# Sparse attention in a six-stage decoder: the channel-swapped rotary projections made from the plain ones by a permutation product

## The chip, the cores and the metric

The kernel runs on one core of a Trainium2 chip, in one launch. The metric is the device time of a launch in microseconds, as the median of several runs. All times in tables and rows are microseconds unless marked ns.

## The reference, cut to what matters

The program is a two-layer decoder on x of shape 4 x 1024 x 256, with six stages, each followed by a residual sum and a layer norm: a recurrent attention, a context mixture, a quantised feed-forward, a sparse attention, a slot attention and a ternary feed-forward. The change lies in the fourth, the sparse attention:

```python
def _rope(x, hd):                       # hd = 16
    xh = x.reshape(b, s, d // hd, hd)
    inv = 1.0 / 10000.0 ** (jnp.arange(hd // 2) * 2.0 / hd)
    ang = jnp.arange(s)[:, None] * inv[None, :]
    cos, sin = jnp.cos(ang)[None, :, None, :], jnp.sin(ang)[None, :, None, :]
    x1, x2 = (xh[..., 0::2], xh[..., 1::2])
    out = jnp.stack([x1 * cos - x2 * sin, x1 * sin + x2 * cos], axis=-1)
    return out.reshape(b, s, d)
q = _rope(x @ Wq, HD)
k = _rope(x @ Wk, HD)
v = x @ Wv
# then: compressed keys and values, two selected blocks of the batch, a window of 64,
# three softmaxes, a gate softmax(x @ Wg + bg) over the three, and out @ Wo + bo
```

So each rotated channel is the plain projection times cosine plus the projection of its pair channel times a signed sine. The kernel calls the second one swapped: channel index xor 1.

## The kernel before, in words

`sparse_attention` (from L1109) holds the whole activation xf channel-major in SBUF: 128 partitions, C = 2 chunks of 128 channels, 4096 tokens. It loops over the batches b = 0 to 3 (B = 4, S = 1024 tokens each), with one hardware loop written out on each engine. Batches don't overlap. Engines meet through counting semaphores only, and each engine works strictly in the order of its own program. One batch goes like this:

1. Projections (TensorE, L1243 to L1253). Eight steps r: which = r // 4 (queries, then keys), m the half of the output channels, t the half of the tokens (W = 512). A step makes two products of 128 x 512 in float32, each summed over the two input chunks: with wq or wk into bank 0, with the column-swapped copy wqs or wks into bank 1 of S_ (even r) or T_ (odd r), two PSUM tensors. In the trace S_ is nsa_scores and T_ is nsa_turned, and one float32 matmul of the source leaves two MATMUL records.
2. Rotation (VectorE, L1517 to L1527). For each step: t1 = bank 0 times cos (L1523, semaphore ropec), t2 = bank 1 times sin (L1524, ropes), the sum into qT or kr (L1527, roped). TensorE may write the banks of step r again when ropes has counted step r - 2. Behind step 7 VectorE makes qsum and the compressed keys (L1532 to L1540), in float32 over 1024 tokens.
3. ScalarE (L1384 to L1392) first copies the batch's x to xb (L1386, semaphore x_copied), which the value projections read. Then it splits the keys by head parity into keo: for each of the four key steps two ACTIVATEs (L1392), each after the roped count of that step.
4. Value and gate projections (TensorE L1260), eight tiles of 128 tokens, banks 2 and 3 of S_ in turn, from the third tile on held by ScalarE's copies out of them (L1396, L1397, semaphore v_moved). These copies stand behind the key splits in ScalarE's program.
5. Selection: TensorE's small importance product L1267 needs qsum_done and kc_added of VectorE and stands behind the value projections; then key transposes (L1275), the top two blocks, the compressed values (L1284) and selected keys (L1290).
6. The loop over the eight query tiles, software-pipelined in slots by `schedule`: scores, softmax, weighting, output product and residual sum. Its order isn't touched.

The loads of the stage's weights are issued by `issue_loads` (L1213 to L1215) on SyncE's queue during the layer norm ahead of it. `lay_out` prepares the arrays on the host and isn't in the metric.

## Time and profile before

| | |
|---|---|
| median of 3 runs | 5046.97 (5043.43 to 5052.5) |
| the profiled execution, its own time | 5045.22 |
| its span in the trace | 5043.4 |
| granted TensorE clock, mean share of full | 0.845 |
| sparse attention in the span | about 2161 to 3151, of which the four batches' phases ahead of the query loop take about 60 each |

Engines: PE is TensorE's matmul, PEld its weight load, DVE VectorE, ACT ScalarE, POOL GpSimd, SPq the DMA queue of SyncE. A row of a view by time gives the start, the length, the engine, the line, what is written from what is read, the count of merged instructions and, in brackets, the idle time before it with what released it. Ends of matmuls are modelled and overlap the next one's start, so their rate is read from starts.

### The profile page before, as it was taken

The page shows a single profiled execution, that of the slowest core. Times are in us where ns is not written, and L with a number is a line of the kernel's source. Part 1 is how long each engine was busy: PE and PEld are TensorE (multiplying, and loading weights), DVE is VectorE, ACT ScalarE, POOL GpSimd, SP SyncE. Part 2 cuts the span into 40 slices and gives each one's busy share as a digit, 9 for nine tenths or more (in the row PEclk, how much of TensorE's full clock was granted, in tenths as well). Part 3 has the DMA queues.
Part 4 walks back from the last instruction along what each step waited for, and adds up shares of the span by engine and source line. Part 5 has one row for each costly group of instructions (what it writes and reads, how often), then busy time and mean ns, then how long its engine had stood idle before and what let it go on. Part 6 is the DMA issues. An engine that isn't in the chain of part 4 may idle for free. (4 is left out here: it accounts for less than half of the span.)

```text
span 5043.4 us, 56974 instructions
## 1 busy us (share of the span) xinstructions
PE 4105.5 (81%) x16590; PEld 2429.5 (48%) x16606; DVE 2881.6 (57%) x6509; ACT 1924.4 (38%) x4079; POOL 509.6 (10%) x655
## 2 busy tenths in 40 slices
PE   6566666666666467789898989899989999999999
PEld 3344455444445343457575757333334444444443
DVE  4999999999999948857474757333341000000001
ACT  5344444444444127735353535545542111111112
POOL 1121111121111111010000000111110000000000
PEclk7676666666666569989797989899999999999999
DMA  0000000000000010000000000000011000000000
GB/s 19 6 8 9 7 8 9 7 8 9 7 8 8 5 44 26 24 10 0 1 0 1 0 1 0 22 0 0 0 42 50 0 0 0 0 0 0 0 0 34
DMA packets 41575, 47.66 MB, mean 9 GB/s; under 512 B 5794, under 2 KB 34004, under 8 KB 40355
## 3 DMA queue, kind: packets, MB, share of 16 engines
q1 hardware_dynamic: 39264, 44.31, 2.6%
q0 software_dynamic: 1024, 0.28, 0.2%
q8 instruction: 76, 1.25, 0.1%
q10 hardware_dynamic: 1088, 0.84, 0.1%
q14 instruction: 123, 0.98, 0.1%
HBM read 36.47 MB, written 8.39 MB: 9 GB/s over the span
## 5 line engine op out<-in xcount | busy, mean ns | idle before, releaser
L416 DVE SCALAR_TENSOR_TENSOR all_x<-ffn_bank,ffn_row_scales,all_x 128x512 f32 (+1 forms) x16 | 12.0, 751 | 972.7 <-PE ffn_bank L372 972.7
L351 PE MATMUL ffn_bank<-ffn_hidden_a,ffn_h 128*128 128x512 f32 x1024 | 440.8, 592 | 0.0
L363 PE MATMUL ffn_bank<-ffn_hidden_b,ffn_h 128*128 128x512 f32 x1024 | 440.8, 592 | 0.0
L2449 DVE TENSOR_TENSOR mesa_far_products<-mesa_far_products 128x128 f32<-128x128 f32 (+22 forms) x656 | 402.9, 614 | 3.3
L2441 DVE TENSOR_TENSOR mesa_far_products<-mesa_U 128x1760 f32<-128x1760 f32 (+3 forms) x224 | 401.7, 1793 | 0.0
L363 PEld LDWEIGHTS ffn_bank<-ffn_hidden_b,ffn_h 128*128 128x128 f32 x1024 | 194.6, 190 | 244.9 <-issue 244.9
L351 PEld LDWEIGHTS ffn_bank<-ffn_hidden_a,ffn_h 128*128 128x128 f32 x1024 | 194.6, 190 | 244.9 <-issue 243.0
L1591 DVE TENSOR_REDUCE nsa_top<-nsa_scores 128x4 f32<-128x256 f32 (+2 forms) x384 | 181.9, 529 | 200.3 <-PE nsa_scores L1310 200.3
L1890 PE MATMUL mesa_bank<-mesa_identity,mesa_k_beta 128*128 128x128 f32 x64 | 21.0, 430 | 273.5 <-ACT mesa_solution L2040 273.5
L1932 PE MATMUL mesa_bank<-mesa_v,mesa_weights 128*128 128x16 f32 x1024 | 183.3, 321 | 73.3 <-DVE mesa_weights L2378 55.3
L1881 PE MATMUL mesa_bank<-mesa_kk,all_x 128*128 128x136 f32 x1024 | 206.5, 363 | 43.5 <-issue 35.8
L1932 PEld LDWEIGHTS mesa_bank<-mesa_v,mesa_weights 128*128 128x128 f32 x1024 | 181.1, 269 | 109.1 <-DVE mesa_weights L2378 82.5
L1865 PE MATMUL mesa_bank<-mesa_log_f_upto,mesa_after 128*128 128x512 f32 x256 | 224.9, 977 | 4.7 <-ACT all_x L2092 4.4
L1881 PEld LDWEIGHTS mesa_bank<-mesa_kk,all_x 128*128 128x128 f32 x1024 | 187.4, 262 | 63.0 <-issue 61.1
L1949 PE MATMUL mesa_bank<-mesa_identity,mesa_o_normed 128*128 128x128 f32 x64 | 22.0, 448 | 235.0 <-POOL mesa_o_normed L2268 235.0
L2092 ACT ACTIVATE all_x<-mesa_bank 128x512 f32<-128x512 f32 x128 | 76.0, 597 | 356.5 <-DVE mesa_weights L2378 324.8
L1340 PE MATMUL nsa_out<-nsa_v_comp_before_tile,nsa_probT 128*128 128x34 f32 x1024 | 203.6, 282 | 2.9 <-ACT nsa_prob_selT L1428 2.9
L1341 PE MATMUL nsa_out<-nsa_v_tile,nsa_probT 128*128 128x34 f32 x1024 | 204.1, 283 | 0.0
L389 ACT ACTIVATE ffn_hidden_b<-ffn_bank,ffn_row_scales 128x512 f32<-128x512 f32 x64 | 44.0, 687 | 398.8 <-PE ffn_bank L351 398.8
L394 ACT ACTIVATE ffn_hidden_a<-ffn_bank,ffn_row_scales 128x512 f32<-128x512 f32 x64 | 44.0, 687 | 395.5 <-PE ffn_bank L363 395.5
L2102 ACT COPY mesa_A<-mesa_bank 128x272 f32<-128x272 f32 x256 | 162.5, 635 | 74.9 <-PE mesa_bank L1881 71.0
L570 PE MATMUL slot_bank<-slot_slots,slot_whhT 128*128 (+1 forms) x384 | 186.8, 624 | 0.0
(454 smaller groups left out, 8639.0 us busy)
## 6 DMA issues: line engine op xcount, KB each, us to landing
mesa_x_chunk<-in_x SPq DMA_DIRECT2D x32, 128.0 KB, 2.5
mesa_x_residual<-in_x SPq DMA_DIRECT2D x32, 128.0 KB, 2.6
x_out<-mesa_wo_out SPq DMA_DIRECT2D x32, 128.0 KB, 2.2
all_x<-x_out SPq DMA_DIRECT2D x8, 512.0 KB, 7.8
ffn_h<-in_h1T SPq DMA_DIRECT2D x1, 4096.0 KB, 16.6
ffn_h<-in_h2T SPq DMA_DIRECT2D x1, 4096.0 KB, 25.7
x_out<-all_x SPq DMA_DIRECT2D x8, 512.0 KB, 3.0
nsa_mask_float<-in_nsa_mask SPq DMA_DIRECT2D x8, 136.0 KB, 2.1
```

What stands on the lines that cost most here:

```text
L351: mm = pe.matmul(ps[4 + m % 2][:], h1[:, c, m * P:(m + 1) * P], ha[:, c, :], start=c == 0, stop=c == CI - 1)
L363: mm = pe.matmul(ps[4 + m % 2][:], h2[:, c, m * P:(m + 1) * P], hb[:, c, :], start=c == 0, stop=c == CI - 1)
L570: mm = pe.matmul(bank[q][:], whhT[:, c, rows[g]], cur[:, c, x], start=c == 0, stop=stop and c == C - 1)
L1340: pe_.matmul(out, pT[:, c % 2, 0, q], vcp_t[:, u, h, :], start=True, stop=False)
L1341: pe_.matmul(out, pT[:, c % 2, 1, q], v_t[:, u, h, :], start=False, stop=True)
L1591: dve.tensor_reduce(mx[:, u, r, :], S_[:, :, cols], AX.X, ALU.max).then_inc(s["max_done"], 1)
L1865: pe.matmul(bk[d % 2][:], after[:], grouped(lfU[:], d), start=True, stop=False)
L1881: mm = pe.matmul(bk[2 + k % 2][:, e * TRI:(e + 1) * TRI], dec[:, u, q, d, j, :], kk[:, head(d, j), :], start=True, stop=True)
L1932: mm = pe.matmul(bk[7][:, h * DH:(h + 1) * DH], pm[:, d % 2, j * L:(j + 1) * L], vs[:, u, q, h * DH:(h + 1) * DH], start=d == 0 and j == 0 ...
L2102: act.copy(AY[:, u, 0:TRI, q * H + h0:q * H + h0 + 2].rearrange("p m e -> p e m"), src).then_inc(s["a_moved"], 1)
L2441: a = step(dve.tensor_tensor(far_p[:, 0:rows * size, :].rearrange("p (i j) s -> p i j s", i=rows), U[:, 0:rows, r:DH + 1, :], U[:, r, 0:ro ...
L2449: a = step(dve.tensor_tensor(far_p[:, 0:half * size, :], far_p[:, 0:half * size, :], far_p[:, (left - half) * size:left * size, :], ALU.add))
```

## The change

The two column-swapped weight arrays go. A 128 x 128 permutation (index xor 1) takes their place, as a fifth, smaller array `swap`. Per step, TensorE makes the plain product into bank 0; ScalarE copies it to a new SBUF tile `raw` (two buffers); TensorE multiplies `raw` by the permutation into bank 1. VectorE's cosine product reads `raw`, its sine product bank 1. TensorE's order is projected(0), projected(1), swapped(0), projected(2), swapped(1) and so on to projected(7), swapped(6), swapped(7). ScalarE's copy of x to xb is cut into two, behind its copies 1 and 3, and its key splits now follow all eight copies.

```diff
--- before.py
+++ after.py
@@ -1125,8 +1125,9 @@
     OW = 3 * G * VA
     NEG = -1e30
     st = Stage(nc, "nsa")
-    names_w = ("wq", "wqs", "wk", "wks", "wo")
-    w = {n: st.sb(n, [P, C, D]) for n in names_w}
+    names_w = ("wq", "wk", "wo", "swap")
+    w = {n: st.sb(n, [P, P] if n == "swap" else [P, C, D]) for n in names_w}
+    raw = st.sb("rope_raw", [P, 2, W])
     wvg, bg = st.sb("wv_and_wg", [P, C, D + 3]), st.sb("bg", [P, 3])
     bo = st.sb("bo", [P, C])
     cos, sin = st.sb("cos", [P, S]), st.sb("sin", [P, S])
@@ -1188,7 +1189,7 @@
              "selk_mm selk_moved kc_split g_logit g_top g_shift g_exp g_sum g_inv gate_done vsel_done vcs_moved tile_copied scores_done "
              "max_done clamp_done shifted exp_done turned pT_moved pv_done o_moved den_done rden_done rg_done weighted two_done att_done att_turned "
              "attT_moved wo_done x_added peT_w pe_sum pew0 ones_set carrier").split()
-    s = {n: st.sem(n) for n in names}
+    s = {n: st.sem(n) for n in names + ["raw_kept", "swap_mm"]}
 
     def head(g, j):
 
@@ -1240,19 +1241,31 @@
                     return xf[:, c, bass.ds(b * S + at, n)]
 
                 pe_.wait_ge(s["shifted"], ONE + 3 * NQ * NG * b)
-                for r in range(8):
+                def projected(r):
                     which, m, t = r // 4, (r // 2) % 2, r % 2
                     if r == 1:
                         pe_.wait_ge(s["pT_moved"], ONE + 3 * NQ * NG * b)
                     if r >= 2:
+                        pe_.wait_ge(s["raw_kept"], ONE + b * 8 + r - 1)
+                    for c in range(C):
+                        mm = pe_.matmul((T_ if r % 2 else S_)[:, 0, :], w[("wq", "wk")[which]][:, c, m * P:(m + 1) * P],
+                                        x(c, t * W, W), start=c == 0, stop=c == C - 1)
+                    mm.then_inc(s["rope_mm"], 1)
+
+                def swapped(r):
+                    pe_.wait_ge(s["raw_kept"], ONE + b * 8 + r + 1)
+                    if r >= 2:
                         pe_.wait_ge(s["ropes"], ONE + b * 8 + r - 1)
-                    for k, name in enumerate((("wq", "wqs"), ("wk", "wks"))[which]):
-                        for c in range(C):
-                            mm = pe_.matmul((T_ if r % 2 else S_)[:, k, :], w[name][:, c, m * P:(m + 1) * P],
-                                            x(c, t * W, W), start=c == 0, stop=c == C - 1)
-                    mm.then_inc(s["rope_mm"], 1)
-
-                pe_.wait_ge(s["x_copied"], ONE + b + 1)
+                    pe_.matmul((T_ if r % 2 else S_)[:, 1, :], w["swap"][:], raw[:, r % 2, :], start=True, stop=True) \
+                        .then_inc(s["swap_mm"], 1)
+
+                for r in range(9):
+                    if r < 8:
+                        projected(r)
+                    if r >= 1:
+                        swapped(r - 1)
+
+                pe_.wait_ge(s["x_copied"], ONE + C * (b + 1))
                 for i in range(NQ):
                     if i >= 2:
                         pe_.wait_ge(s["v_moved"], ONE + b * 2 * NQ + 2 * (i - 1))
@@ -1382,8 +1395,17 @@
             act.wait_ge(s["here"], ONE + 16 * len(loads))
             act.wait_ge(s["consts"], ONE + 8)
             with act.Fori(0, B) as b:
-                act.wait_ge(s["v_mm"], ONE + b * NQ)
-                act.copy(xb[:], xf[:, :, bass.ts(b, S)]).then_inc(s["x_copied"], 1)
+                for r in range(8):
+                    act.wait_ge(s["rope_mm"], ONE + b * 8 + r + 1)
+                    if r >= 2:
+                        act.wait_ge(s["swap_mm"], ONE + b * 8 + r - 1)
+                        act.wait_ge(s["ropec"], ONE + b * 8 + r - 1)
+                    act.copy(raw[:, r % 2, :], (T_ if r % 2 else S_)[:, 0, :]).then_inc(s["raw_kept"], 1)
+                    if r == 1:
+                        act.wait_ge(s["v_mm"], ONE + b * NQ)
+                        act.copy(xb[:, 0, :], xf[:, 0, bass.ts(b, S)]).then_inc(s["x_copied"], 1)
+                    if r == 3:
+                        act.copy(xb[:, 1, :], xf[:, 1, bass.ts(b, S)]).then_inc(s["x_copied"], 1)
                 for r in range(4):
                     m, t = r // 2, r % 2
                     x = slice(t * W, (t + 1) * W)
@@ -1518,9 +1540,10 @@
                     which, m, t = r // 4, (r // 2) % 2, r % 2
                     x = slice(t * W, (t + 1) * W)
                     src = T_ if r % 2 else S_
-                    dve.wait_ge(s["rope_mm"], ONE + b * 8 + r + 1)
+                    dve.wait_ge(s["raw_kept"], ONE + b * 8 + r + 1)
                     dve.wait_ge(s["roped"], ONE + b * 8 + max(r - 1, 0))
-                    dve.tensor_tensor(t1[:, r % 2, :], src[:, 0, :], cos[:, x], ALU.mult).then_inc(s["ropec"], 1)
+                    dve.tensor_tensor(t1[:, r % 2, :], raw[:, r % 2, :], cos[:, x], ALU.mult).then_inc(s["ropec"], 1)
+                    dve.wait_ge(s["swap_mm"], ONE + b * 8 + r + 1)
                     dve.tensor_tensor(t2[:, r % 2, :], src[:, 1, :], sin[:, x], ALU.mult).then_inc(s["ropes"], 1)
                     dve.wait_ge(s["ropes"], ONE + b * 8 + r + 1)
                     dve.wait_ge(s["ropec"], ONE + b * 8 + r + 1)
@@ -2626,8 +2649,7 @@
 
         h = 8 * (np.arange(16) // 8) + 2 * (np.arange(16) % 4) + np.arange(16) // 4 % 2
         io["nsa_wo"] = rows_in_chunks(n["L1_attn_Wo"].reshape(16, 16, D)[h].reshape(D, D))
-        swapped = np.arange(D) ^ 1
-        io["nsa_wqs"], io["nsa_wks"] = io["nsa_wq"][:, :, swapped], io["nsa_wk"][:, :, swapped]
+        io["nsa_swap"] = np.eye(P, dtype=np.float32)[np.arange(P) ^ 1]
         io["nsa_bg"] = np.ascontiguousarray(np.broadcast_to(n["L1_attn_bg"], (P, 3)))
         io["nsa_bo"] = np.ascontiguousarray(columns(n["L1_attn_bo"]))
         io["nsa_wk_comp"] = np.ascontiguousarray(np.broadcast_to(n["L1_attn_wk_comp"], (P, 16)))
```

## Rows read from the trace of the kernel before

**Rows 1.** The page's busy times: engine, busy time, share of span, instructions

```profile
PE 4105.5 (81%) x16590; PEld 2429.5 (48%) x16606; DVE 2881.6 (57%) x6509; ACT 1924.4 (38%) x4079; POOL 509.6 (10%) x655
```

**Rows 2.** By time, TensorE: batch starts; last, batch 3's ninth record

```profile
2165.72 3.78 PE L1251 MATMUL nsa_scores<-all_x,nsa_wq 128*128 x4 [7.95 <-POOL nsa_v_selected L1467]
...
2416.92 3.67 PE L1251 MATMUL nsa_scores<-all_x,nsa_wq 128*128 x4 [1.72 <-issue]
...
2667.11 3.78 PE L1251 MATMUL nsa_scores<-all_x,nsa_wq 128*128 x4 [2.17 <-issue]
...
2913.69 3.78 PE L1251 MATMUL nsa_scores<-all_x,nsa_wq 128*128 x4 [1.65 <-issue]
...
2919.69 1.88 PE L1251 MATMUL nsa_turned<-all_x,nsa_wq 128*128 x4
```

**Rows 3.** By time, batch 0: steps 2 and 7, then VectorE and ScalarE

```profile
2175.38 1.88 PE L1251 MATMUL nsa_scores<-all_x,nsa_wq 128*128 x4
...
2192.55 1.88 PE L1251 MATMUL nsa_turned<-all_x,nsa_wk 128*128 x4
2194.26 1.88 PE L1251 MATMUL nsa_turned<-all_x,nsa_wks 128*128 x4
...
2195.98 1.92 PE L1260 MATMUL nsa_scores<-nsa_wv_and_wg,nsa_x_row 128*128 128x259 f32 x8
2196.18 0.69 DVE L1523 TENSOR_TENSOR nsa_rope_cos<-nsa_turned,nsa_cos 128x512 f32<-128x512 f32 x1 [1.42 <-PE nsa_turned L1251]
2196.79 0.68 DVE L1524 TENSOR_TENSOR nsa_rope_sin<-nsa_turned,nsa_sin 128x512 f32<-128x512 f32 x1
2197.51 0.69 DVE L1527 TENSOR_TENSOR nsa_kT<-nsa_rope_cos,nsa_rope_sin 128x512 f32<-128x512 f32 x1
2198.23 1.33 ACT L1392 ACTIVATE nsa_k_even_odd<-nsa_kT,nsa_head_parity 128x512 f32<-128x512 f32 x2 [2.10 <-DVE nsa_kT L1527]
2199.47 0.35 ACT L1396 COPY nsa_v<-nsa_scores 128x256 f32<-128x256 f32 x1
```

**Rows 4.** By time, batches 0 and 1: value projections, L1267, L1284

```profile
2199.94 5.52 PE L1260 MATMUL nsa_scores<-nsa_wv_and_wg,nsa_x_row 128*128 128x259 f32 x24 [2.04 <-ACT nsa_gate_logit L1397]
...
2206.24 0.38 PE L1267 MATMUL nsa_scores<-nsa_k_comp,nsa_q_sum 128*1 128x64 f32 x4 [0.78 <-DVE nsa_k_comp L1540]
...
2212.11 5.38 PE L1284 MATMUL nsa_scores<-nsa_v,nsa_comp_and_selected 128*128 128x256 f32 x16 [1.83 <-DVE nsa_comp_and_selected L1562]
...
2450.12 7.20 PE L1260 MATMUL nsa_scores<-nsa_wv_and_wg,nsa_x_row 128*128 128x259 f32 x24 [2.04 <-ACT nsa_gate_logit L1397]
...
2457.26 0.39 PE L1267 MATMUL nsa_scores<-nsa_k_comp,nsa_q_sum 128*1 128x64 f32 x4
...
2463.13 3.69 PE L1284 MATMUL nsa_scores<-nsa_v,nsa_comp_and_selected 128*128 128x256 f32 x16 [1.83 <-DVE nsa_comp_and_selected L1562]
```

**Rows 5.** Groups by line and form: count, busy us, mean ns, idle before

```profile
L1426 ACT COPY nsa_probT<-nsa_turned 128x512 f32<-128x512 f32 x256 | 138.5, 589 | 44.7 <-PE nsa_turned L1321 44.7
...
L1527 DVE TENSOR_TENSOR nsa_kT<-nsa_rope_cos,nsa_rope_sin 128x512 f32<-128x512 f32 x16 | 11.1, 692 | 0.6
...
L1523 DVE TENSOR_TENSOR nsa_rope_cos<-nsa_turned,nsa_cos 128x512 f32<-128x512 f32 x16 | 11.1, 691 | 22.3 <-PE nsa_turned L1251 22.3
...
L1386 ACT COPY nsa_x_row<-all_x 128x2048 f32 x4 | 7.6, 1898 | 7.0 <-POOL nsa_v_selected L1467 6.5 <-issue 0.5
```

**Rows 6.** View by time, batch 0's end: TensorE behind a ScalarE copy

```profile
2412.70 0.37 ACT L1439 COPY nsa_attentionT<-nsa_turned 128x256 f32<-128x256 f32 x1 [4.33 <-PE nsa_turned L1349]
2413.12 2.07 PE L1356 MATMUL nsa_out<-nsa_attentionT,nsa_wo 128*128 128x128 f32 x8 [0.46 <-ACT nsa_attentionT L1439]
```

**Rows 7.** The tile nsa_wqs: its load; duration ns min/median/max, first and last start

```profile
L1215 SPq DMA_DIRECT2D nsa_wqs<-in_nsa_wqs x1: 426/426/426, 2131.6 to 2131.6; - x1
...
DMA to landing us min/median/max: 3.5/3.5/3.5
```

**Rows 8.** Windows, query loops of batches 0, 3: busy per engine, clock, DMA, GB/s

```profile
2226.00:2416.90 190.90, 178.88 (x1357) 140.10 (x1356) 124.19 (x312) 93.33 (x169) 13.98 (x30) 0.89 0.00 1
...
2974.00:3150.00 176.00, 167.89 (x1346) 131.93 (x1346) 121.87 (x305) 90.92 (x167) 13.98 (x30) 0.96 0.00 1
```

## Prediction: the working, the rivals and the numbers

> **What bounds the kernel now.** I read the page's busy times first [rows 1]: TensorE is busy 81% of the whole program, but the change touches one stage of six, so the share decides nothing. The chain of waits at the end of the page covers the last layer norm alone and says nothing of this stage. So the views by time decide. The starts of the first projection matmul of each batch, 2165.72, 2416.92, 2667.11 and 2913.69 us [rows 2], cut the sparse stage into four batches of about 250 us. Within a batch the engines do one phase after another: eight projection steps, the value projections, the selection, then the loop over query tiles.
>
> In the projection phase the reader is to look at the starts of the matmul groups [rows 3]. A group "x4" is one product over both chunks: each float32 matmul of the source leaves two records. Groups start 1.716 us apart without an idle gap, and from 2175.38 to 2195.98 there are twelve such groups, 48 records in 20.60 us, so 0.4292 us a record. A step r is two groups, 3.43 us. VectorE does two products and a sum per step (starts at +0.20, +0.81 and +1.52 us after the end of the step's matmuls) and then waits 1.42 us for TensorE. ScalarE has nothing to do for most of it: it waits 2.10 us between pairs of key splits. So the steps are bound by TensorE's rate, with VectorE 41% idle.
>
> Behind the last step two chains run side by side [rows 4]. VectorE reduces and ends with L1540; the importance product L1267 needs that. TensorE and ScalarE do the value projections: the first two tiles at once, then TensorE waits 2.04 us until ScalarE is through with its splits and frees a bank. In batch 0, and alike in 2 and 3, L1267 still waits 0.78 us for VectorE; in batch 1 the 24 records took 7.20 us instead of 5.52 (the granted clock was low for part of them) and L1267 followed them without any wait for VectorE.
>
> **What is removed, added, moved.** Of each batch's 64 projection records (8 steps x 8), the change removes the 32 against wqs and wks and adds 8 matmuls against the permutation, 16 records of the same 128x128 by 128x512 float32 shape. Net 16 records: 16 x 0.4292 = 6.87 us a batch, 27.5 us over four. At the start of a batch TensorE runs at its lower level for a while: in batch 3 the first eight records take 6.00 us, until 2919.69, where eight at full clock take 3.43 [rows 2]. It is a stretch of time, not a set of records, so I count each removed record at the full-clock price. If the removed ones were cold ones, the gain would be larger; I give that nothing.
>
> *The copies.* ScalarE gets eight copies PSUM to SBUF of 128x512. The same form is L1426, 0.589 us [rows 5], so 4.7 us a batch. Is it beside other work? In the new order TensorE does projected(r+1), 1.716 us, between projected(r) and swapped(r), and swapped(r-1), 0.858 us, before that. A reader of PSUM starts 0.20 us after the next group's start [rows 3], and TensorE follows ScalarE's end by 0.05 us (copy of L1439 ends 2413.07, next matmul 2413.12) [rows 6]. So a copy is usable 0.20 + 0.59 + 0.05 = 0.84 us behind its projection and has 2.57 us of cover: it costs nothing. Only the last has a shorter cover, swapped(6) alone, 0.858 us against 0.84: nothing to 0.2 us a batch (0.19 being an exposed weight load). I take 0. Without cover each copy would cost its 0.84 us.
>
> *The x_row copy*, 1.90 us in one piece [rows 5], becomes two halves of about 1 us behind copies 1 and 3. Copies are due every 2.575 us (six records) and 0.59 + 1.0 fits. Nobody waits: the value projections come four steps later. Cost nothing.
>
> *VectorE.* The cosine product now reads SBUF. No row has that product from SBUF, but L1527 reads two SBUF operands of the same size in 0.692 us against 0.691 us from PSUM [rows 5]: no change. VectorE's step stays at 0.61 + 0.72 + 0.61 to 0.72, so 1.94 to 2.05 us; a wait between the first two can make the 0.61 a 0.72 too, 2.16 us. All are under 2.575, so TensorE stays the bound. The Trainium skill (VectorE: DVE Perf Modes, the section on the TRN2 errata) charges a VectorE operation with a PSUM source 62 cycles more than one from SBUF. By that each cosine product would become an estimated 0.065 us shorter, and as only step 7's lies on the path, 0.26 us in the whole sum; this trace disagrees, with 0.691 and 0.692 us.
>
> *The tail of the steps.* Here a wait moves. Swapped(6) and swapped(7) stand back to back, 0.86 us apart, while VectorE needs about 2 us per step, and t1(7) is queued behind t2(6) and the sum of step 6. Count from the end of projected(7): swapped(6) ends at 0.86, t2(6) starts at 1.06, its sum at 1.78, t1(7) at 2.39, t2(7) at 3.00, the last sum at 3.72, over at 4.41. The value projections start at 1.72. So the rotated keys are complete 2.69 us behind that start; before it is 2.22 (2195.98 to 2198.20). Given back: 0.47 us a batch, up to 0.8 with the longer pitches.
>
> *The key splits.* ScalarE's eight splits now queue behind copy(7), since the copies come first in its program; before, six of them ran in the gaps. A pair takes 1.24 us from start to start [rows 3]. From 0.79 two pairs run to 3.27, the third to 4.51, and the fourth, needing the last sum at 4.41, to 5.75. Then the value copies begin, 4.03 us behind the value projections' start against 3.49 now (2195.98 to 2199.47): 0.54 us given back where that chain comes last, in batch 1. In the others the 0.78 us of slack shrinks by 0.07 and VectorE stays last. TensorE's idle time before L1260's second group grows from 2.04 to 2.6 us.
>
> *The rest.* Two loads of wqs and wks go and one small load comes, on SP's queue; they were issued near 2131.6 us and landed 3.5 us later [rows 7], 30 us ahead of need, and the stage start waits for POOL's constants: nothing. Two more semaphores to set and clear: nothing that shows.
>
> **The sum.** -27.5 + 3 x 0.47 + 0.54 = -25.5 us. The profiled execution took 5045.2 us around its span of 5043.4; it is 1.8 below the median of the three timed runs, 5046.97. 5046.97 - 25.5 = 5021.5 us.
>
> **Rivals.**
> (a) *The low clock moves into the value projections.* TensorE's idle time ahead of L1260 grows, and in batch 1 the chip was already at the lower level there. Price from rows 4: 7.20 - 5.52 = 1.7 us, less the 0.7 of slack and less what L1284 gains when the low stretch is spent (3.69 against 5.38 us). Without that return and in four batches, 4 x 1.7 = 7 us: 5028. For it: batch 1. Against it: three of four batches with the same 2.04 us wait didn't. Chance 0.17.
> (b) *The copy lies on the path.* If swapped(r) in effect waited for its own copy without other work between, a step would be 1.72 + 0.84 + 0.86 = 3.42 us, the 3.43 of now: no change, 5047. The program order speaks against it, the copy's 2.57 us of cover too. Beside this stands the advice of the Trainium skill (VectorE: DVE Perf Modes, Rules for kernel authors) that a copy out of PSUM pays where many operations follow; here one VectorE operation and one matmul do. With half of the copies exposed, 16 x 0.84 = 13 us are lost: 5035. Chance 0.09 for the two together.
> (c) *Slower.* With two engines handing over in each step TensorE could lose its full clock through the phase. At half the clock, 0.858 us a record, a step of six is 5.15 us against 3.43, +1.72 x 32 = 55 us: 5102. It decides from about a third of the phase's records on: 15 of the 48 at the lower level, 0.429 us more each, use up the 6.4 us that a batch gains. For it: the slow records behind each loop [rows 2]. Against it: no wait is left open within the phase by the count above. Chance 0.04.
> (d) *More than forecast*: fewer cold records, or a loop whose low-clock stretches fall better. The query loops of batch 0 and of batch 3 had a granted clock of 0.89 and 0.96 [rows 8] for the same work, which is worth several us either way. Down to 5012. Chance 0.10.
> The forecast itself: 0.60.
>
> **How the numbers follow.** The forecast's own bounds are the tail (up to 0.8 + 0.2 instead of 0.47 us, 2 us in all), and the drift of the clock in the loops, some 5 us. With (a) and (d) and the partial case of (b), the range 5012 to 5035 holds 8 in 10 or a little more. About 0.2%, 10 us, is what a measurement of this kernel can tell from no change. Faster by more than that: forecast, (a), (d), 0.87, less a little for the full case of (b); I say 0.86, 0.10 for within, 0.04 for slower.
>
> **What would show it.** Per step six matmul records in 2.575 us without a gap, between steps 1 and 7; VectorE's wait in a step falling from 1.42 to about 0.5 us; copies of about 0.59 us ending well ahead of the permutation's matmuls; rotated keys complete 2.7 us, first value copy 4.0 us behind the start of the value projections; first projection to L1267 shorter by 6.3 to 6.4 us per batch. Gaps ahead of the permutation's matmuls mean (b); records 0.86 us apart beyond the first 6 us mean (c). If VectorE's pitch is over 2.575 us, TensorE isn't the bound any more and the forecast is wrong there.

## The result and the profile after

| | before | after |
|---|---|---|
| median | 5047.0 | 5019.1 (5016.5 to 5023.2) |
| profiled execution, its span | 5043.4 | 5016.7 |

The ratio is 0.9945 with a 95% interval of 0.9927 to 0.9962, so 27.9 us less between the medians, faster by more than the 0.2% that can be told apart. The forecast was 25.5 us less, 5021.5 us.

The page's busy times of the kernel after, which answer to [rows 1]; TensorE has 48 fewer matmul records than before there, though the edit takes out 64, as some records are missing from a trace:

```profile
PE 4082.5 (81%) x16542; PEld 2418.1 (48%) x16542; DVE 2882.6 (57%) x6509; ACT 1942.9 (39%) x4115; POOL 500.5 (10%) x655
```

The view by time of batch 0 of the kernel after, all engines, answers to [rows 3]. L1251 is the projection, L1259 the permutation, L1403 the copy, L1545, L1547 and L1550 the cosine, sine and sum, L1414 the key splits, L1273 the value projections:

```profile
2179.52 1.02 PE L1259 MATMUL nsa_scores<-nsa_rope_raw,nsa_swap 128*128 128x512 f32 x2
2179.72 0.59 ACT L1403 COPY nsa_rope_raw<-nsa_turned 128x512 f32<-128x512 f32 x1 [1.99 <-PE nsa_turned L1251]
...
2180.38 1.88 PE L1251 MATMUL nsa_scores<-all_x,nsa_wk 128*128 x4
...
2182.09 1.02 PE L1259 MATMUL nsa_turned<-nsa_rope_raw,nsa_swap 128*128 128x512 f32 x2
...
2183.15 0.69 DVE L1547 TENSOR_TENSOR nsa_rope_sin<-nsa_turned,nsa_sin 128x512 f32<-128x512 f32 x1 [0.56 <-PE nsa_turned L1259]
...
2184.67 1.02 PE L1259 MATMUL nsa_scores<-nsa_rope_raw,nsa_swap 128*128 128x512 f32 x2
2184.87 0.59 ACT L1403 COPY nsa_rope_raw<-nsa_turned 128x512 f32<-128x512 f32 x1 [1.99 <-PE nsa_turned L1251]
...
2185.35 5.09 ACT L1414 ACTIVATE nsa_k_even_odd<-nsa_kT,nsa_head_parity 128x512 f32<-128x512 f32 x8
...
2185.53 1.10 PE L1259 MATMUL nsa_turned<-nsa_rope_raw,nsa_swap 128*128 128x512 f32 x2
...
2186.47 1.91 PE L1273 MATMUL nsa_scores<-nsa_wv_and_wg,nsa_x_row 128*128 128x259 f32 x8
2188.38 0.69 DVE L1550 TENSOR_TENSOR nsa_kT<-nsa_rope_cos,nsa_rope_sin 128x512 f32<-128x512 f32 x1
...
2190.35 0.35 ACT L1418 COPY nsa_v<-nsa_scores 128x256 f32<-128x256 f32 x1
```

The reader sees the step of six records: permutation products start at 2179.52 and 2182.09, 2.57 us apart, with no idle time in brackets on any TensorE row. The copy of 2179.72 is over at 2180.31 and its product starts only at 2182.09. VectorE waits 0.34 to 0.56 us a step, 1.42 before. At the end the two permutation products stand back to back and VectorE runs after them without a wait to 2189.07.

Per batch, read from the starts in the views by time (us behind the batch's first projection; "keys" is the end of the last rotation sum, "scores" the first score matmul, L1306 before and L1319 after):

```
            value proj.  keys    2nd value group (its length)  L1267   scores
before b0      30.26    32.48    34.22 (5.52)                  40.52   59.33
before b1      29.25    31.46    33.20 (7.20)                  40.34   57.49
before b2      30.44    32.66    34.40 (5.52)                  40.70   59.51
before b3      30.03    32.25    33.99 (5.52)                  40.29   59.02
after  b0      23.43    26.03    27.77 (5.52)                  34.07   52.56
after  b1      22.90    25.50    27.24 (7.20)                  34.37   51.42
after  b2      23.73    26.33    28.07 (5.52)                  34.36   53.02
after  b3      22.77    25.37    27.11 (7.21)                  34.25   51.30
```

L1267 (L1280 after) comes earlier by 6.45, 5.97, 6.34 and 6.04 us, the scores by 6.77, 6.07, 6.49 and 7.72, 27.05 us in all. Up to L1267 that is 24.80 us of the 27.05; the other 2.25 came behind it. The four query loops together (from the first scores to the next batch, the last one to the next layer norm), which the change doesn't touch, took 758.6 us before and 761.5 after; the stage's first matmul came 2.7 us earlier in the program. So of the span's 26.7 us less, 27.05 come from the phases ahead of the query loops, and the two parts that the change leaves alone nearly cancel (+2.9 and -2.7).

The forms that the sum priced, in the kernel after (groups by line and form as [rows 5]):

```profile
L1545 DVE TENSOR_TENSOR nsa_rope_cos<-nsa_rope_raw,nsa_cos 128x512 f32<-128x512 f32 x32 | 22.1, 691 | 23.4 <-ACT nsa_rope_raw L1403 23.4
L1403 ACT COPY nsa_rope_raw<-nsa_turned 128x512 f32<-128x512 f32 x16 | 9.4, 586 | 30.9 <-PE nsa_turned L1251 30.9
L1408 ACT COPY nsa_x_row<-all_x 128x1024 f32 x4 | 4.2, 1048 | 0.0
```

The cosine product from SBUF takes 691 ns, the copy 586, half of the x_row copy 1048.

Rows of the value projections in batches 0 and 1 of the kernel after, TensorE by time, answer to [rows 4]:

```profile
2190.81 5.52 PE L1273 MATMUL nsa_scores<-nsa_wv_and_wg,nsa_x_row 128*128 128x259 f32 x24 [2.43 <-ACT nsa_gate_logit L1419]
```

```profile
2433.70 7.20 PE L1273 MATMUL nsa_scores<-nsa_wv_and_wg,nsa_x_row 128*128 128x259 f32 x24 [2.43 <-ACT nsa_gate_logit L1419]
2440.83 0.38 PE L1280 MATMUL nsa_scores<-nsa_k_comp,nsa_q_sum 128*1 128x64 f32 x4
...
2446.70 3.69 PE L1297 MATMUL nsa_scores<-nsa_v,nsa_comp_and_selected 128*128 128x256 f32 x16 [1.83 <-DVE nsa_comp_and_selected L1585]
```

The gap ahead of the second group is 2.43 us, 2.04 before. Two of four batches have the slow group (1 and 3), one before, and where it stands L1297 (L1284 before) takes 3.69 us, where the other batches show 5.15 and 5.30 (5.27 to 5.38 before).

### The profile page after: what moved, and what is told of

It reads as the page before. It is cut to its first block and busy times, and to the rows that moved or that the text cites. A ratio compares the mean times of both kernels' runs of the same rounds, so it can differ in the third digit from the quotient of the medians.

```text
span 5016.7 us, 56957 instructions
## 1 busy us (share of the span) xinstructions
PE 4082.5 (81%) x16542; PEld 2418.1 (48%) x16542; DVE 2882.6 (57%) x6509; ACT 1942.9 (39%) x4115; POOL 500.5 (10%) x655
```

## The experiments

Each ran beside the kernel before on the same chip. The medians of the kernel before were 5047.5 us beside e1 to e4, 5044.9 beside e5 and e6, 5047.6 beside e7 to e9 and 5046.1 beside e10. The code edits are shown in part.

### e1: the permutation directly behind its projection

```diff
-                for r in range(9):
-                    if r < 8:
-                        projected(r)
-                    if r >= 1:
-                        swapped(r - 1)
+                for r in range(8):
+                    projected(r)
+                    swapped(r)
```

> TensorE's order is changed alone: swapped(r) stands directly behind projected(r), so nothing covers the copy. Theory A (the gain is 16 records fewer per batch, and it exists because the order gives each copy 2.57 us of cover): a step becomes 1.72 (four records) + 0.84 (0.20 hand-over, 0.59 copy, 0.05 back) + 0.86 (two records) = 3.42 us, the start of the value projections lies about 30 us behind the batch start as in the kernel before (23.4 in the changed one), and the time is 5043 to 5050 us. If the waiting also lowers the granted clock within the phase, up to 5100. Theory B (fewer records are the gain whatever the order, copies are cheap in themselves): 5019 us, step 2.6 us.

Measured: 5055.8 us (5043.9 to 5060.2), ratio 1.0012 (1.0003 to 1.0022). Its view by time, batch 1, all engines:

```profile
2425.67 0.59 ACT L1401 COPY nsa_rope_raw<-nsa_scores 128x512 f32<-128x512 f32 x1 [1.99 <-PE nsa_scores L1251]
...
2426.30 1.12 PE L1259 MATMUL nsa_scores<-nsa_rope_raw,nsa_swap 128*128 128x512 f32 x2 [0.68 <-ACT nsa_rope_raw L1401]
2427.27 1.88 PE L1251 MATMUL nsa_turned<-all_x,nsa_wq 128*128 x4
...
2429.18 0.59 ACT L1401 COPY nsa_rope_raw<-nsa_turned 128x512 f32<-128x512 f32 x1 [2.93 <-PE nsa_turned L1251]
...
2429.82 1.12 PE L1259 MATMUL nsa_turned<-nsa_rope_raw,nsa_swap 128*128 128x512 f32 x2 [0.68 <-ACT nsa_rope_raw L1401]
2430.78 1.88 PE L1251 MATMUL nsa_scores<-all_x,nsa_wk 128*128 x4
```

TensorE does the same products as in the changed kernel, and the whole gain is gone: theory B falls. Each permutation product waits 0.68 us for its copy, 0.84 us from the end of the projection's records (2427.27 + 1.716 = 2428.99) to 2429.82. A step is 3.52 us, 2426.30 to 2429.82, 0.10 more than I counted: behind a real wait the two records take 0.96 us to the next start (2429.82 to 2430.78) instead of 0.86. That is 3 us over 32 steps. L1267 came 41.3 to 41.9 us behind the batch starts, 4.1 us later in all than before. The clock didn't fall through the phase (granted 0.99 from 2418 to 2445 us), so the 5100 us case is out too. The median is 6 us above the top of what I had expected and 8 us above the kernel before; the later L1267 explains 4 of these 8, and the rest isn't explained.

### e2: every copy made twice

```diff
+                    act.wait_ge(s["raw_kept"], ONE + b * 8 + r)
+                    act.copy(spare[:], (T_ if r % 2 else S_)[:, 0, :])
                     act.copy(raw[:, r % 2, :], (T_ if r % 2 else S_)[:, 0, :]).then_inc(s["raw_kept"], 1)
```

> ScalarE makes each copy twice, first into a spare tile. Theory A (copies are hidden by 2.57 us of cover): usable 0.20 + 0.48 + 0.59 + 0.05 = 1.32 us behind the projection, still hidden; steps stay at 2.575 us; only the last copy's cover of 0.86 us is exceeded, by 0.46 us; VectorE is late at the end anyway, so only the value chain shifts by 0.5 us. Time 5019 to 5022. Theory B (a copy lies on the path of each step): 32 x 0.48 = 15 us more, 5034.

Measured: 5023.6 us (5018.6 to 5035.7), ratio 0.9956 (0.9939 to 0.9973). Batch 1, the last two permutation products:

```profile
2422.97 1.02 PE L1260 MATMUL nsa_turned<-nsa_rope_raw,nsa_swap 128*128 128x512 f32 x2
...
2425.54 1.02 PE L1260 MATMUL nsa_scores<-nsa_rope_raw,nsa_swap 128*128 128x512 f32 x2
2425.74 0.59 ACT L1405 COPY nsa_rope_spare<-nsa_turned 128x512 f32<-128x512 f32 x1 [1.50 <-PE nsa_turned L1252]
2426.22 0.59 ACT L1406 COPY nsa_rope_raw<-nsa_turned 128x512 f32<-128x512 f32 x1
...
2426.87 1.12 PE L1260 MATMUL nsa_turned<-nsa_rope_raw,nsa_swap 128*128 128x512 f32 x2 [0.30 <-ACT nsa_rope_raw L1406]
...
2427.83 1.91 PE L1274 MATMUL nsa_scores<-nsa_wv_and_wg,nsa_x_row 128*128 128x259 f32 x8
```

The edit also waits for the copy before, which keeps the order. Steps stay at 2.57 us (2422.97 to 2425.54) though each pair of copies now takes 1.07 us (2425.74 to 2426.81) and not 0.59, so a copy has no price within the steps. Only swapped(7) waits, 0.30 us by its row and 2426.87 - 2425.54 = 1.33 us behind swapped(6) instead of 0.86. The 5034 us of theory B is out; the median is 1.6 us above what theory A allowed. L1267 came 34.8 to 35.3 us behind the batch starts, 0.76 us later on average than in the changed kernel; in all four batches the second value group took 7.20 us.

### e3: the copies without the permutation

```diff
+                    for k, name in enumerate((("wq", "wqs"), ("wk", "wks"))[which]):
+                        for c in range(C):
+                            mm = pe_.matmul((T_ if r % 2 else S_)[:, k, :], w[name][:, c, m * P:(m + 1) * P],
+                                            x(c, t * W, W), start=c == 0, stop=c == C - 1)
-                    pe_.matmul((T_ if r % 2 else S_)[:, 1, :], w["swap"][:], raw[:, r % 2, :], start=True, stop=True) \
```

(against the changed kernel, and shortened: the order of the kernel before, both swapped weight arrays and their loads are back too.)

> The two products against wq, wqs or wk, wks are kept as in the kernel before; the copies, the cosine product from the copy, the halved x_row copy and the late key splits are as in the changed kernel. Theory A: steps stay 3.43 us (TensorE's rate), the rotated keys are complete 2.86 us behind the start of the value projections (2.22 before), the first value copy starts 5.75 us behind it (3.49 before), and L1267 comes 1.5 us later in batches whose VectorE slack was 0.78 us, 2.3 us later in batch 1: 7 us over the kernel before, 5054. Theory B (part of the gain comes from the copy, the SBUF source of the cosine product or the halved x_row copy): at or under 5047, down to 5035.

Measured: 5055.5 us (5053.3 to 5059.8), ratio 1.0015 (1.0006 to 1.0025), 8.0 us above the kernel before against 7 expected. Its view by time, all engines, batch 1, the last step:

```profile
2440.53 1.88 PE L1253 MATMUL nsa_turned<-all_x,nsa_wk 128*128 x4
...
2443.96 1.91 PE L1262 MATMUL nsa_scores<-nsa_wv_and_wg,nsa_x_row 128*128 128x259 f32 x8
...
2446.10 0.69 DVE L1537 TENSOR_TENSOR nsa_kT<-nsa_rope_cos,nsa_rope_sin 128x512 f32<-128x512 f32 x1
...
2449.55 0.36 ACT L1406 COPY nsa_v<-nsa_scores 128x256 f32<-128x256 f32 x1
```

Steps were 3.43 us, the keys complete 2.83 us and the first value copy 5.6 us behind the start of the value projections (2.86 and 5.75 expected). So the rest of the edit, without the removed records, is a loss; the gain comes from the records. The size of the loss doesn't carry over to the changed kernel: there the first value copy starts 3.88 us behind the value projections and not 5.6, since ScalarE's last copy starts 1.6 us ahead of them (2184.87 against 2186.47) and in e3 0.2 us behind.

### e4: no second product

```diff
-                    if r >= 1:
-                        swapped(r - 1)
-                    dve.tensor_tensor(t2[:, r % 2, :], src[:, 1, :], sin[:, x], ALU.mult).then_inc(s["ropes"], 1)
+                    dve.tensor_tensor(t2[:, r % 2, :], raw[:, r % 2, :], sin[:, x], ALU.mult).then_inc(s["ropes"], 1)
```

> The permutation product is left out; the sine product reads the same copy as the cosine product, so the rotation is computed from the plain projection alone. It asks what comes next when TensorE's records fall from 48 to 32 a batch. Theory A: VectorE's pitch is the next bound, 0.61 + 0.72 + 0.61 = 1.94 us a step; rotated keys complete about 21 us behind the batch start (26.0 in the changed kernel), but ScalarE's eight splits queue behind its last copy, the value chain ends about 30.5 us behind the start and L1267 gains only some 3.2 us a batch: 5006 us. If the splits didn't matter, 4999. Theory B (the step is held by hand-overs between engines and not by TensorE's records): steps above 2.4 us and 5016 us or more.

Measured: 5001.1 us (4996.6 to 5006.6), ratio 0.991 (0.9894 to 0.9927). This kernel leaves out the product with the pair channel, so its output isn't the reference's; only its time is of use. VectorE by time, batch 1:

```profile
2408.28 0.69 DVE L1546 TENSOR_TENSOR nsa_qT<-nsa_rope_cos,nsa_rope_sin 128x512 f32<-128x512 f32 x1
2408.89 0.68 DVE L1542 TENSOR_TENSOR nsa_rope_cos<-nsa_rope_raw,nsa_cos 128x512 f32<-128x512 f32 x1
2409.49 0.68 DVE L1543 TENSOR_TENSOR nsa_rope_sin<-nsa_rope_raw,nsa_sin 128x512 f32<-128x512 f32 x1
2410.20 0.69 DVE L1546 TENSOR_TENSOR nsa_qT<-nsa_rope_cos,nsa_rope_sin 128x512 f32<-128x512 f32 x1
```

VectorE runs without a wait, 1.92 us a step (2408.28 to 2410.20): it is the next bound, 0.65 us below TensorE's 2.575. Keys were complete 20.0 to 20.9 us behind the batch starts, as expected. L1267 came at 30.24, 30.25, 28.96 and 30.12 us, 4.4 us earlier than in the changed kernel on average where I had expected 3.2; the time is 5 us under the 5006.

### e5: the key splits moved behind the gate's exponential

```diff
                 act.activation(ge[:], gl[:], ACT.Exp).then_inc(s["g_exp"], 1)
+                for r in range(4):
+                    m, t = r // 2, r % 2
+                    act.wait_ge(s["roped"], ONE + b * 8 + 5 + r)
```

(the loop is moved whole, from ahead of the value copies.) The changed kernel ran once more beside it:

> The changed kernel once more, beside the two versions below on one chip: 5019 us as before.

> The changed kernel with ScalarE's eight key splits moved from ahead of the value copies to behind the exponential of the gate, where ScalarE waits 6 us. Theory A: the value copies start right behind their products, TensorE's 2.43 us gap ahead of L1260's second group closes, the value chain ends some 7 us behind its start and L1267 waits for VectorE in every batch; that gives 0.8 us in each batch where the value chain was last (batches 1 and 3 of the profiled execution) and nothing in the others; the low stretch of the clock that sat in the gap's wake may come back in L1284: 5015 to 5020. Rival: the splits now hold up POOL's tile copies or ScalarE's later copies, slower by up to 4 x 2.5 = 10 us: 5029.

Measured: the changed kernel 5020.9 us (5018.6 to 5030.1), ratio 0.9954 (0.9941 to 0.9968); e5 5036.2 us (5019.0 to 5038.2), ratio 0.9975 (0.9966 to 0.9984). Slower by 15 us between the medians, above both the 5015 to 5020 that I expected and the rival's 5029. The two intervals still overlap by a hair (up to 0.9968, from 0.9966), and its second run below was 5030.2 us, so the size is some 10 to 15 us. The TensorE views of e5 and then of the changed kernel's second run, batch 1:

```profile
2434.19 7.17 PE L1273 MATMUL nsa_scores<-nsa_wv_and_wg,nsa_x_row 128*128 128x259 f32 x32
2444.83 0.38 PE L1280 MATMUL nsa_scores<-nsa_k_comp,nsa_q_sum 128*1 128x64 f32 x4 [3.47 <-DVE nsa_k_comp L1563]
...
2446.05 3.42 PE L1288 MATMUL nsa_turned<-nsa_identity,nsa_kT 128*128 128x128 f32 x12 [0.24 <-ACT nsa_k_token L1417]
...
2451.81 5.83 PE L1297 MATMUL nsa_scores<-nsa_v,nsa_comp_and_selected 128*128 128x256 f32 x16 [1.83 <-DVE nsa_comp_and_selected L1585]
...
2465.13 1.08 PE L1319 MATMUL nsa_scores<-nsa_mask_tile,nsa_identity_b 128*128 128x272 bf16 x4 [3.19 <-ACT nsa_k_tile L1438]
```

```profile
2431.36 7.20 PE L1273 MATMUL nsa_scores<-nsa_wv_and_wg,nsa_x_row 128*128 128x259 f32 x24 [2.43 <-ACT nsa_gate_logit L1419]
2438.49 0.39 PE L1280 MATMUL nsa_scores<-nsa_k_comp,nsa_q_sum 128*1 128x64 f32 x4
...
2444.37 3.69 PE L1297 MATMUL nsa_scores<-nsa_v,nsa_comp_and_selected 128*128 128x256 f32 x16 [1.83 <-DVE nsa_comp_and_selected L1585]
...
2455.55 1.08 PE L1319 MATMUL nsa_scores<-nsa_mask_tile,nsa_identity_b 128*128 128x272 bf16 x4 [3.19 <-ACT nsa_k_tile L1438]
```

The value projections do run through in e5, and L1267 comes 33.2 us behind the batch start and not 34.6. But the idle time is only moved: L1267 now waits 3.47 us for VectorE, and what stands behind it runs slowly. The windows of e5 (busy time and count of each engine, then the granted clock, DMA share and GB/s) stand ahead of the wait, behind it, and at L1297:

```profile
2434.00:2441.00 7.00, 7.00 (x33) 5.86 (x31) 6.67 (x10) 3.06 (x14) 0.00 (x0) 1.00 0.00 0
2444.80:2449.80 5.00, 4.66 (x22) 2.93 (x22) 1.02 (x6) 3.01 (x10) 0.00 (x0) 0.61 0.00 0
2451.80:2457.60 5.80, 5.79 (x17) 4.49 (x17) 1.65 (x13) 3.09 (x6) 1.89 (x4) 0.62 0.01 3
```

1.00 ahead, 0.61 and 0.62 behind, so for most of that time the lower level of 1.2 GHz. The scores start 53.5 us behind the batch start against 51.6, and over the four batches 6.4 us later in all. That is less than half of the profiles' 13.5 us; 3.2 lie in the query loops and 3.3 ahead of the stage, where the code is the same.

### e6: late splits, and the query sums within the steps

```diff
+                    if r in (2, 4):
+                        c = r // 2 - 1
...
+                        dve.wait_ge(s["roped"], ONE + b * 8 + r)
+                        dve.tensor_reduce(qsum[:, c:c + 1], qT[:, c, :], AX.X, ALU.add).then_inc(s["qsum_done"], 1)
```

> As the run before, and VectorE's two sums over the queries (1.14 us pitch each) moved into the projection steps, behind the sums of steps 2 and 4. VectorE has 0.56 us of slack in each step of 2.575 us, and more in the slow first ones, so 2.3 us fit by step 7. Theory A: L1267 waits for VectorE alone, and comes 2.3 us earlier in each batch: 9 us under e5, 5006 to 5011. Rival (the sums delay t2 and hold TensorE's permutation products, or the end of the steps): half of it or nothing, 5015 to 5020.

Measured: 5016.5 us (5012.1 to 5022.6), ratio 0.9946 (0.9933 to 0.996). L1267 comes at 31.28, 31.21, 30.69 and 31.27 us, 3.3 earlier than in the changed kernel's second run, and the steps are as long as there: the sums fit in VectorE's slack. The scores start only 1.4 us earlier on average (51.21, 51.22, 49.40, 51.23 against 51.48, 51.63, 54.08, 51.61). What stands between runs slower. Batch 1:

```profile
2437.13 5.38 PE L1297 MATMUL nsa_scores<-nsa_v,nsa_comp_and_selected 128*128 128x256 f32 x16 [1.83 <-DVE nsa_comp_and_selected L1589]
...
2443.06 5.04 PE L1303 MATMUL nsa_turned<-nsa_comp_and_selected,nsa_k_token 128*128 128x16 f32 x32
```

L1297 took 5.38 us in all four batches, against 3.69 in three of four in the changed kernel's second run, and L1303 4.97 to 5.04 in three batches, against 3.75 in three there. So the 5006 to 5011 us that I expected was missed, and the 5015 to 5020 of the rival came, by another way: the sums held up nothing. The gain over the changed kernel isn't clear of the intervals.

### e7, e8, e9: TensorE's gaps filled with useless products

```diff
+                def fill(k, out=None):
+                    for _ in range(k):
+                        pe_.matmul(O_[:] if out is None else out, w["swap"][:], raw[:, 1, :], start=True, stop=True)
+                    if i == 2:
+                        pe_.wait_ge(s["x_added"], ONE + C * NQ * b)
+                        fill(2)
```

e7 has this edit on the changed kernel; e8 adds `fill(2)` ahead of L1297, `fill(3)` ahead of the first scores and `fill(4)` ahead of a batch's last attention transpose; e9 is e6 with the last three and `fill(1)` ahead of L1267.

> The changed kernel, and TensorE fills its 2.43 us gap ahead of L1260's second group (here L1273) with two more permutation products into a bank that nothing reads (1.72 us at full clock, useless work). Asks whether the gap is what puts the low clock into the value projections (7.20 instead of 5.52 us for 24 records in some batches). Theory A (it is, and the low stretch only moves from one place to another): the 24 records take 5.52 us in all batches, L1267 waits for VectorE in all, but L1284 (here L1297) takes 5.38 instead of 3.69 us: 5018 to 5024, no difference. Theory B (the low stretch goes away): L1297 at 3.69 us as well, 4 us less: 5016. Theory C (the low stretch comes whatever TensorE does there): 7.20 stays.

> As the run before, with fillers too in the gaps ahead of L1297 (two products), ahead of the first scores (three) and, at the end of each batch, in the 4 us in which TensorE waits for VectorE's last attention tile (four). Theory A (the clock falls only behind idle gaps, and a falling clock costs what the slow records show): the projection phase starts at full clock, 48 records in 20.6 us instead of 22.4 to 23.4 up to the value projections, 5.52 and 3.69 us in the two places: per batch 2.3 + 0.3 + 0.8 + up to 1.7 us less, 16 to 20 us in all: 5000 to 5005. Rival: the chip's clock falls for other reasons or fillers delay the work behind them: 5018 or more.

> The version with late key splits and early query sums, with the fillers ahead of L1267 (one product), L1284, the first scores and at the end of a batch. Theory A: in that version what L1267 gained (3.3 us a batch) was lost again to low-clock matmuls behind it; with the clock kept up it stays: 3 us a batch under the run before, 4990 to 4995. Rival: as before, no better than 5012.

Measured: e7 5018.7 us (5017.0 to 5023.7), ratio 0.9949 (0.9935 to 0.9963); e8 5011.5 (5006.8 to 5018.6), 0.9939 (0.9926 to 0.9953); e9 5007.1 (5001.8 to 5015.8), 0.9928 (0.9915 to 0.9942).

In e7 the second value group took 5.52 us in all four batches, but L1297 (here L1304) 6.62, 6.69, 3.69 and 6.71 us. The windows of its batch 1 from the second value group on:

```profile
2438.71:2442.00 3.29, 3.29 (x15) 2.88 (x16) 3.22 (x4) 1.52 (x8) 0.00 (x0) 1.00 0.00 0
...
2450.80:2458.00 7.20, 7.12 (x18) 5.37 (x18) 1.72 (x13) 0.00 (x0) 4.18 (x9) 0.57 0.01 2
```

The clock is full in the value projections (1.00) and low (0.57) one phase further on. In three batches the low stretch moved, theory A, and cost more there than expected (6.62 to 6.71 us against 5.38); in batch 2 it was in neither place (5.52 and 3.69). The scores started 6.4 us later in all than in the changed kernel's second run, the query loops took 757 us together against 768, and the time stayed.

In e8 L1297 took 3.69 us in all four batches, and the time is 7 us under that of e7, not the 16 to 20 expected. The batch start didn't become faster:

```profile
2390.29 6.37 PE L1246 MATMUL nsa_scores<-nsa_rope_raw,nsa_swap 128*128 128x512 f32 x8
...
2401.56 2.85 PE L1255 MATMUL nsa_scores<-all_x,nsa_wq 128*128 x4 [3.06 <-issue]
```

The four fillers themselves ran at the lower level (6.2 us for eight records) and a wait of 3.06 us follows at the head of the loop; the value projections still started 22.4 to 23.1 us behind the batch start, as without them. e9 is the fastest of the kernels that compute the whole, with L1267 at 29.2 to 31.8 and the scores at 47.3 to 49.8 us; the 4990 to 4995 us that I expected was missed by 12 us. Its interval just overlaps that of the changed kernel's second run (0.9941 to 0.9968), measured on another chip. Its windows in batch 1 show what theory A of e8 had wrong:

```profile
2439.40:2451.40 12.00, 11.81 (x64) 8.79 (x64) 4.05 (x26) 7.52 (x19) 4.13 (x9) 1.00 0.00 1
2451.50:2454.80 3.30, 3.30 (x6) 1.04 (x5) 0.00 (x0) 1.48 (x6) 0.42 (x1) 0.50 0.00 0
```

TensorE was busy 11.81 of 12.00 us at the full clock, with no wait over 0.2 us, and then the clock fell to 0.50. In e8's batch 0, too, the granted clock was 0.50 from 2388.9 us on, ahead of the fillers and under most of them, and the last wait ahead of it was one of 0.92 us. So the clock doesn't fall behind idle gaps only, and full gaps don't keep it up. In e9's window the low stretch fell on useless products, where it does less harm; how much of e8's and e9's gain is due to that isn't shown.

### e10: e5 with its gap filled

```diff
+                pe_.wait_ge(s["x_added"], ONE + C * NQ * b)
+                fill(3)
                 pe_.wait_ge(s["ropes"], ONE + b * 8 + 8)
```

> The version with late key splits, which took 5036 us, and three useless permutation products in TensorE's 3.48 us gap ahead of L1267 (2.6 us at full clock). Asks why late splits were slower although L1267 came earlier. Theory A (the idle gap, now ahead of L1267, brings the low clock to everything up to the scores): with the gap filled, L1267 stays at 33.2 to 33.6 us behind the batch start, L1297 takes 3.7 to 5.4 instead of 5.8 to 6.1 us, the scores start 2 to 3 us earlier, and the time falls by 8 to 15 us, to 5021 to 5028. Theory B (the splits hold up POOL's or ScalarE's later copies): nothing changes, 5036.

> The version with late key splits once more on this chip, as the comparison: 5036 us.

Measured: e10 5023.8 us (5018.0 to 5027.4), ratio 0.9956 (0.9942 to 0.9969); e5 again 5030.2 us (5018.8 to 5038.1), ratio 0.9966 (0.9954 to 0.9977), 6 us under the 5036 expected. In three of e10's batches L1297 took 3.69 us and the scores started at 50.0 to 50.3 us, with the splits as late as in e5 (53.8 to 54.1 in its second run). That takes theory B out: late splits by themselves hold up nothing. In batch 1 the filler didn't help: 6.65 us and 56.4. The times of the two overlap in their intervals, so the 6 us between them are a direction and no more. Nor is e10 faster than the changed kernel (5020.9 us).

## The prediction's steps, one by one

**TensorE's rate bounds the steps, and the order hides the copies: right.** Steps went from 3.43 to 2.57 us. e3 keeps everything but the removed records and loses the gain; e1 keeps the records and loses the cover, and loses the gain as well. Both are needed. The Trainium skill (VectorE: DVE Perf Modes, Rules for kernel authors), named in rival (b), advises to copy from PSUM to SBUF first where many operations on a matmul's output follow. In e1, where the copy for two readers is exposed, it costs 0.84 us a step and the gain is gone; under its cover the same copy costs nothing here. e2 shows that a copy of double length is still hidden within the steps.

**16 records at the full-clock price, the slow start untouched: right.** The value projections start 6.83, 6.35, 6.71 and 7.26 us earlier, 6.79 on average against 6.87.

**VectorE's product from SBUF costs the same: right.** 691 ns against 691 and 692 in [rows 5]. The rule of the Trainium skill (VectorE: DVE Perf Modes, the section on the TRN2 errata) of 62 cycles less for an SBUF source isn't seen in this case; it would have changed the sum by an estimated 0.26 us.

**The tail: right in kind, mis-sized by 0.09 us a batch.** I put the keys 2.69 us behind the start of the value projections; it is 2.60. The last permutation product is where: its start is 0.86 us behind the one before as counted, but the next start is 0.94 us on, 0.08 of its wait for the copy, for which I took 0 from a range of 0 to 0.2. The first value copy is at 3.88 us against 4.03 expected.

**The value chain comes last in one batch: missed.** It does in two (1 and 3), as the slow value group stood in two batches, and in all four in the second profile of the changed kernel. That is rival (a) in kind, which I gave 0.17 and 5028 us. Its price was wrong: each of these batches lost 0.84 us up to L1267 against the other two (11.47 and 11.48 us behind the start of the value projections, 10.64 and 10.63 in the others), while L1297 took 3.69 us instead of 5.15 to 5.38 in five of the six batches with a slow group in the two profiles of the changed kernel. The return that I had set aside in that rival's sum is nearly the rule, and batch 3 gained 7.72 us up to the scores, the most of the four.

**The total: right, with luck in it.** -25.5 was counted, -27.9 measured. What I had counted ends at L1267, and there the profiles show -24.8: two batches gained 6.45 and 6.34 us, about the forecast 6.3 to 6.4, the two with the slow value group 5.97 and 6.04. Behind L1267 stand 2.25 us that I hadn't counted, 1.6 of them the slow stretch of L1284 in batch 3 that went elsewhere. And the 2.9 us that the loops lost were made up by 2.7 ahead of the stage, which isn't the change's doing as far as is known: over all the profiles the stage started at 2160.2 to 2166.5 us. The drift of some 5 us that I allowed for the query loops was, if anything, small: the two profiles of the changed kernel differ by 6.6 us there (761.5 and 768.1), and e7's by 11 from the second, for the same loop code.

Left open: what decides when the low stretch comes. The runs show that it often follows a wait and moves when the waits are changed, but also that it comes without one (e9), and not how to be rid of it.

## What to carry to other kernels

When a second product is a fixed permutation of the first one's output channels, one multiply by the permutation costs half of a second projection over two input chunks; it pays when the copy that it needs has another product between, here 0.84 us of hand-over under 1.7 us or more of matmuls, and gives nothing when placed directly behind (e1). Before moving work off a chain, look at where TensorE's wait goes: closing a 2.4 us gap in e5 opened one of 3.5 us in front of another phase, and the scores came 1.6 us a batch later though L1267 came 1.1 us earlier; with that gap filled (e10) they came earlier than in the changed kernel in three of four batches. After such a change read the next engine's pitch: here VectorE's 1.92 us a step is the next bound, which e4 reached without the second product.

## What the runs showed of the chip that I had not expected

- The low clock moves with the waits, though not with them alone. A wait of 2.04 us was followed by a slow value group in one batch of four, one of 2.34 us in three of four (e1) and four of four (e2), one of 2.43 us in two of four and then four of four, one of 3.47 us (e5) by a granted clock of 0.61 over the next 5 us in the window shown. In e9 the clock fell to 0.50 behind 12.00 us with TensorE busy for 11.81 of them.
- Two records of 512 columns behind a real wait take 0.96 us to the next start (e1), 0.86 in a stream.
- Fillers didn't keep the clock up: e8's four ran slowly themselves in batch 0 (6.2 us), and the next phase didn't become faster.
